# Attention preparation moved to GpSimd and all instruction lists reordered in an eight-core cross-attention and mixture-of-slots kernel

**Profiler page.** The page is one execution under the profiler, slowest core; times in us unless marked ns, Lnnn a source line. Parts: engine busy times, 40 slices in busy tenths (PEclk is TensorE's granted clock), DMA queues, the critical chain, the costliest instruction groups (busy, mean ns, idle before and its releaser), DMA issues.

```text
span 347.9 us, 8664 instructions; the slowest of 8 cores (345.8 to 347.9 us)
## 1 busy us (share of the span) xinstructions
PE 329.2 (95%) x3109; PEld 267.2 (77%) x3109; DVE 283.4 (81%) x522; ACT 267.4 (77%) x603; POOL 274.4 (79%) x299
## 2 busy tenths in 40 slices
PE   7797789999999899998999999999999999999996
PEld 7666468988778467877767878788788788788765
DVE  2889797788997899999898898788879779789613
ACT  1769875789174769999979889988878878878820
POOL 4236489879989957899999999999879788789740
PEclk9989899999999999999999999999999999999999
DMA  6999501131611547997603499290090180180001
GB/s 155 265 206 278 139 8 33 33 62 30 92 33 36 113 95 168 263 246 111 122 20 67 92 263 244 53 253 19 12 254 10 27 246 3 40 237 0 2 2 60
DMA packets 65845, 38.21 MB, mean 110 GB/s; under 512 B 40860, under 2 KB 65239, under 8 KB 65547
## 3 DMA queue, kind: packets, MB, share of 16 engines
q1 hardware_dynamic: 65785, 37.65, 46.2%
q10 hardware_dynamic: 18, 0.00, 0.0%
HBM read 26.53 MB, written 0.52 MB: 78 GB/s over the span
## 4 chain that ended last, share of the span: by engine, by line
PE 63%; POOL 11%; issue 10%; DVE 9%; ACT 4%; DMA 2%; SPq 1%; DVEq 0%; POOLq 0%; ACTq 0%
PE log_ps L1223 22%; PE slot_ps L1240 8%; PE out_ps L1271 5%; POOL r_gate L535 5%; PE misc_ps L1257 3%; PE slot_ps L1183 3%; PE misc_ps L1187 3%; PE slot_ps L1187 3%; PE misc_ps L1183 3%; POOL r_ctx L543 3%; PE out_ps L1120 2%; DMA r_x<-in_x 2%; POOL r_diff L549 2%; PE log_ps L1103 2%; PE log_ps L1165 2%
## 5 line engine op out<-in xcount | busy, mean ns | idle before, releaser
L1223 PE MATMUL log_ps<-r_phi,r_x 128*128 128x256 f16 x1152 | 133.9, 273 | 2.4 <-DVE r_at L984 2.0
L1223 PEld LDWEIGHTS log_ps<-r_phi,r_x 128*128 128x128 f16 x1152 | 112.0, 98 | 18.2 <-issue 4.9
L535 POOL TENSOR_TENSOR r_gate<-r_at 128x512 f32<-128x512 f32 x64 | 81.9, 1283 | 10.4 <-ACT r_at L717 10.1
L968 DVE TENSOR_REDUCE r_attn<-log_ps 128x256 f32<-128x768 f32 x64 | 61.0, 953 | 14.3 <-PE log_ps L1223 13.7
L984 DVE SCALAR_TENSOR_TENSOR r_at<-r_attn,log_ps 128x768 f32<-128x768 f32 x64 | 60.8, 951 | 1.6
L543 POOL TENSOR_TENSOR r_ctx<-r_gate 128x256 f32<-128x256 f32 x64 | 50.8, 798 | 6.0 <-DVE r_ctx L976 4.7
L717 ACT ACTIVATE r_at<-r_at 128x768 f32<-128x768 f32 x64 | 53.0, 830 | 1.0
L549 POOL TENSOR_TENSOR r_diff<-r_cut,r_diff 128x256 f16<-128x256 f32 x64 | 47.7, 752 | 6.6 <-ACT r_diff L739 6.5
L1240 PE MATMUL slot_ps<-r_diff,r_own 128*128 128x256 f16 x384 | 49.6, 273 | 0.5 <-POOL r_diff L549 0.5
L976 DVE SCALAR_TENSOR_TENSOR r_ctx<-r_at,r_ctx 128x256 f32<-128x256 f32 x64 | 42.1, 665 | 6.8 <-ACT r_ctx L731 6.2
L1240 PEld LDWEIGHTS slot_ps<-r_diff,r_own 128*128 128x128 f16 x384 | 37.1, 98 | 7.3 <-POOL r_diff L549 2.0
(11 more groups left out here) (147 smaller groups left out, 590.9 us busy)
## 6 DMA issues: line engine op xcount, KB each, us to landing
r_w<-in_L_ffn_W SPq DMA_DIRECT2D x8, 2048.0 KB, 11.3
r_x<-in_x SPq DMA_DIRECT2D x7, 512.0 KB, 13.5
r_own<-in_L_ffn_phi SPq DMA_DIRECT2D x1, 2048.0 KB, 10.1
r_diff<-in_L_ffn_b SPq DMA_DIRECT2D x32, 64.0 KB, 7.8
r_w<-in_L_xattn_W_qv SPq DMA_DIRECT2D x1, 1024.0 KB, 9.9
r_x<-in_x SPq DMA_DIRECT2D x4, 128.0 KB, 3.0
out<-r_x SPq DMA_DIRECT2D x4, 128.0 KB, 1.8
r_w<-in_ctx SPq DMA_DIRECT2D x1, 308.0 KB
```

Source lines behind the costliest of these rows:

```text
L535: pool.tensor_tensor(pair_sum[:, s % 2], e[:, 0:2], e[:, 2:4], ALU.add).then_inc(pair_ready, 1)
L968: dve.tensor_reduce(top[:, s % 2], diffs_ps[s % 2].rearrange("p b n -> p n b"), AX.X, ALU.max).then_inc(diff_top, 1)
L1223: last = pe.matmul(diffs_ps[s % 2][:, b - 1], dxt[:, g, xs, t, h], phh[:, ws, h, c * CW:c * CW + CW], start=(n == 0 and h == 0), stop=(n = ...
```

**Starting point.**

- time, median of 3 runs: 352.6 us (351.85 to 352.84)
- profiled execution: its own time: 349.84 us
- its span on the slowest core: 347.9 us (cores 345.8 to 347.9)
- TensorE (PE) busy: 329.2 us, 95%
- VectorE (DVE) busy: 283.4 us, 81%
- ScalarE (ACT) busy: 267.4 us, 77%
- GpSimd (POOL) busy: 274.4 us, 79%
- granted TensorE clock, mean of the cores: 0.985 to 1.0

**Task.**

```python
w1, w2, w3 = (w_sim[:d], w_sim[d:2 * d], w_sim[2 * d:])
Sim = (encoder_hc @ w1)[:, :, None] + (decoder_hq @ w2)[:, None, :] + jnp.einsum('bid,bjd->bij', encoder_hc * w3, decoder_hq) + b_sim[0]
A = jax.nn.softmax(Sim, axis=2)
hq_hat = jnp.einsum('bij,bjd->bid', A, decoder_hq)
Batt = jax.nn.softmax(jnp.max(Sim, axis=2), axis=1)
hc_bar = jnp.einsum('bi,bid->bd', Batt, encoder_hc)[:, None, :]
feats = jnp.concatenate([encoder_hc, hq_hat, encoder_hc * hq_hat, encoder_hc * hc_hat], axis=-1)
hcq = feats @ W_qv + b_qv
...
logits = jnp.einsum('bmd,dnp->bmnp', x, phi)
dispatch = jax.nn.softmax(logits, axis=0)
combine = jax.nn.softmax(logits.reshape(bsz, m, n * p), axis=-1).reshape(bsz, m, n, p)
slots = jnp.einsum('bmd,bmnp->bnpd', x, dispatch)
y = jnp.einsum('bnpd,nde->bnpe', slots, W) + b[None, :, None, :]
out = jnp.einsum('bnpd,bmnp->bmd', y, combine)
...
x = x + _L0_xattn_ref(_layernorm(x, axis=-1), ctx_1024, ...)
x = x + _L0_ffn_ref(_layernorm(x, axis=-1), ...)
```

**Modification.** GpSimd instead of VectorE makes the similarity weights (`sim_weights`) and the low halves of the context (`context_low`) and of a block of value weights (`w3_low`). For the first three attention groups (`SOFT = 3`), ScalarE writes the exponentials to SBUF (`attn32`) and no longer back into PSUM, VectorE makes only the reciprocal, and GpSimd multiplies and makes the low half; the next similarity waits then for the exponentials alone. The bias is added to the value weights by a product over 128 rows, 127 of them zero, in place of one row. There are 22 `warm` calls in place of 16. The call lists of all five engines are ordered anew, and the last eight of the 64 steps have lists of their own.

```diff
+SOFT = 3
...
+        attn32 = r_attn[:, 0:GT * J].rearrange("p (t j) -> p t j", t=GT)
...
+        bqv_rows = r_diff[:, 0:D]
         bqv_row = r_diff[0:1, 0:D]
...
             load_first(0); load_first(1); load_first(2); load_first(3); load_context(); load_x(1); load_wqv()
-            load_x(2); load_x(3); load_x(4); load_x(5); load_x(6); place_context(); turn_attn(0); load_phi()
-            turn_attn(1); place_values(); load_x(7); turn_attn(2); turn_attn(3); turn_attn(4); turn_attn(5)
-            turn_xn2(0); turn_attn(6); turn_xn2(1); turn_attn(7); turn_x1(2, 0); turn_x1(2, 1); turn_x1(4, 0)
-            turn_x1(3, 0); turn_x1(3, 1); turn_x1(4, 1); turn_x1(6, 0); turn_x1(6, 1); turn_x1(5, 0); turn_x1(5, 1)
+            load_x(2); load_x(3); load_x(4); load_x(5); load_x(6); place_context(); turn_attn(0); load_x(7)
+            place_values(); turn_attn(1); load_phi(); turn_attn(2); turn_attn(4); turn_attn(3); turn_attn(5)
+            turn_attn(6); turn_xn2(0); turn_xn2(1); turn_x1(2, 0); turn_attn(7); turn_x1(3, 0); turn_x1(2, 1)
...
+            pool.memset(bqv_rows, 0.0).then_inc(bqv_zero, 1)
...
+            def attn_scale(g):
+
+                pool.wait_ge(sim_inverse, g + 1)
+                pool.tensor_tensor(attn32, attn32, sim_inv.unsqueeze(2).broadcast_to([P, GT, J]), ALU.mult).then_inc(attn_even, 1)
+
+            def attn_low(g):
+                pool.wait_ge(attn_hi, g + 1)
+                pool.tensor_tensor(attn_cut[:, g % 2, :, 2 * J:3 * J], attn32, attn_cut[:, g % 2, :, 0:J],
+                                   ALU.subtract).then_inc(attn_ready, 1)
+
...
+            def context_low():
+                pool.wait_ge(hq_hi, 1)
+                pool.tensor_tensor(hq_low, hq, hqh[0:J, HI], ALU.subtract).then_inc(hq_lo, 1)
+
+            def w3_low():
+                pool.wait_ge(w3_hi, 1)
+                pool.tensor_tensor(w3h[:, LO], wqv[:, 2 * H:3 * H], w3h[:, HI], ALU.subtract).then_inc(w3_lo, 1)
+
+            def sim_weights():
+
+                pool.wait_ge(hqt_ready, 1)
+                pool.wait_ge(wsim_set, 1)
+                for h in range(H):
+                    last = pool.tensor_scalar(simw32[:, h], hqt[:, h], wsim[:, 2, h:h + 1], wsim[:, 0, h:h + 1],
+                                             ALU.mult, ALU.add)
+                link(last)
+                link(pool.tensor_copy(simwh[:, HI], simw32))
+                pool.tensor_tensor(simwh[:, LO], simw32, simwh[:, HI], ALU.subtract).then_inc(simw_ready, 1)
 
             def weights_low(turn):
...
-            root(0, 0); root(0, 1); root(0, 2); root(0, 3); root(0, 4); sum_x(0); root(0, 5); root(0, 6); gated_low(0)
-            sum_x(1); phi_low(0); phi_low(1); gated_low(1); sum_x(2); root(0, 7); phi_low(2); gated_low(2); sum_x(3)
-            root(1, 0); phi_low(3); gated_low(3); sum_x(4); root(1, 1); gated_low(4); root(1, 2); sum_x(5); less(2)
...
+            root(0, 0); root(0, 1); sim_weights(); context_low(); root(0, 2); attn_scale(0); root(0, 3); attn_low(0)
+            root(0, 4); sum_x(0); attn_scale(1); w3_low(); root(0, 5); attn_low(1); root(0, 6); attn_scale(2)
+            gated_low(0); sum_x(1); attn_low(2); root(0, 7); gated_low(1); phi_low(0); sum_x(2); phi_low(1); root(1, 0)
+            gated_low(2); sum_x(3); phi_low(2); phi_low(3); gated_low(3); sum_x(4); root(1, 1); root(1, 2)
+            gated_low(4); sum_x(5); less(2); gated_low(5); sum_x(6); root(1, 3); gated_low(6); root(1, 4); sum_x(7)
...
+            act.wait_ge(bqv_zero, 1)
             act.dma_start(bqv_row, b_qv.rearrange("(a d) -> a d", a=1)).then_inc(small_in, 16)
...
             def attn_exp(g):
 
                 act.wait_ge(sim_top, g + 1)
+                if 0 < g < SOFT:
+                    act.wait_ge(attn_ready, g)
+                if g == SOFT:
+                    act.wait_ge(attn_even, g)
+                to = attn32 if g < SOFT else sims
                 for i in range(GT):
                     t = g * GT + i
-                    last = act.activation(sims[:, i], sims[:, i], ACT.Exp, bias=neg_sim[:, t:t + 1], accum_out=sim_sum[:, i:i + 1])
+                    last = act.activation(to[:, i], sims[:, i], ACT.Exp, bias=neg_sim[:, t:t + 1], accum_out=sim_sum[:, i:i + 1])
                 last.then_inc(sim_exp, 1)
 
...
                     act.wait_ge(at_in[g - 2], 16)
                 act.activation(attn_cut[:, g % 2, :, 0:2 * J].rearrange("p t (c j) -> p t c j", c=2),
-                               sims.unsqueeze(2).broadcast_to([P, GT, 2, J]), ACT.Copy).then_inc(attn_hi, 1)
+                               (attn32 if g < SOFT else sims).unsqueeze(2).broadcast_to([P, GT, 2, J]), ACT.Copy).then_inc(attn_hi, 1)
...
-            context_copy(); hq_high(); norm_x(0); x_high(0, 1); x_high(0, 0); norm_x(1); attn_exp(0); x_high(1, 1)
-            x_high(1, 0); attn_high(0); norm_x(2); norm_x(3); x_high(2, 1); w3_high(); x_high(2, 0); attn_exp(1)
...
+            norm_x(0); context_copy(); x_high(0, 1); norm_x(1); x_high(0, 0); hq_high(); x_high(1, 1); x_high(1, 0)
+            attn_exp(0); norm_x(2); attn_high(0); context_high(); w3_high(); x_high(2, 1); x_high(2, 0); attn_exp(1)
+            norm_x(3); row_exp(0); attn_high(1); norm_x(4); x_high(3, 1); x_high(3, 0); attn_exp(2); gated_high(0)
+            norm_x(5); wx_high(0); x_high(4, 0); attn_exp(3); x_high(4, 1); attn_high(2); attn_high(3); row_exp(1)
...
-            def sim_weights():
-
-                dve.wait_ge(hqt_ready, 1)
-                dve.wait_ge(wsim_set, 1)
-                for h in range(H):
-                    last = dve.tensor_scalar(simw32[:, h], hqt[:, h], wsim[:, 2, h:h + 1], wsim[:, 0, h:h + 1],
-                                             ALU.mult, ALU.add)
-                link(last)
-                link(dve.tensor_copy(simwh[:, HI], simw32))
-                dve.tensor_tensor(simwh[:, LO], simw32, simwh[:, HI], ALU.subtract).then_inc(simw_ready, 1)
-
...
-            def context_low():
-                dve.wait_ge(hq_hi, 1)
-                dve.tensor_tensor(hq_low, hq, hqh[0:J, HI], ALU.subtract).then_inc(hq_lo, 1)
-
...
-            def w3_low():
-                dve.wait_ge(w3_hi, 1)
-                dve.tensor_tensor(w3h[:, LO], wqv[:, 2 * H:3 * H], w3h[:, HI], ALU.subtract).then_inc(w3_lo, 1)
-
...
+            def attn_inverse(g):
+
+                dve.wait_ge(sim_exp, g + 1)
+                dve.reciprocal(sim_inv, sim_sum).then_inc(sim_inverse, 1)
+
             def attn_low(g):
                 dve.wait_ge(attn_hi, g + 1)
+                if g == SOFT:
+                    dve.wait_ge(attn_ready, g)
                 dve.tensor_tensor(attn_cut[:, g % 2, :, 2 * J:3 * J], sims, attn_cut[:, g % 2, :, 0:J], ALU.subtract).then_inc(attn_ready, 1)
...
-            stats_x(0); wsim_copy(); stats_x(1); context_row(); sim_weights(); x_low(0, 1); x_low(0, 0); context_low()
-            sim_most(0); stats_x(2); attn_divide(0); stats_x(3); attn_low(0); x_low(1, 1); x_low(1, 0); stats_x(4)
-            stats_x(5); sim_most(1); batch_top_local(0); x_low(2, 1); x_low(2, 0); row_cut(0); attn_divide(1)
...
+            stats_x(0); stats_x(1); wsim_copy(); x_low(0, 1); context_row(); x_low(0, 0); stats_x(2); sim_most(0)
+            stats_x(3); attn_inverse(0); x_low(1, 0); x_low(1, 1); stats_x(4); stats_x(5); sim_most(1)
+            batch_top_local(0); x_low(2, 1); values_low(); row_cut(0); attn_inverse(1); stats_x(6); x_low(2, 0)
+            gate(0, 1); gate(0, 0); sim_most(2); row_copy(0); x_low(3, 1); bar(0); x_low(3, 0); attn_inverse(2)
...
-                    pe.matmul(hw_ps[b], ones[0:1, 0:J], bqv_row, start=False, stop=True).then_inc(hw_done, 1)
+                    pe.matmul(hw_ps[b], ones[:, 0:J], bqv_rows, start=False, stop=True).then_inc(hw_done, 1)
...
+                elif g <= SOFT:
+                    pe.wait_ge(sim_exp, g)
...
-            warm(0); warm(1); turn_wsim(); warm(2); warm(3); warm(4); warm(5); warm(6); turn_context(); warm(7)
-            warm(8); context_row(); warm(9); warm(10); warm(11); warm(12); turn_x(0, 0); turn_x(0, 1); warm(13)
-            warm(14); similarity(0); turn_x(1, 0); turn_x(1, 1); values(); turn_x(2, 0); turn_x(2, 1); similarity(1)
-            warm(15); spread_top(0); turn_x(3, 1); hat(0, 0); turn_x(3, 0); similarity(2); batch_row(0); hat(0, 1)
...
+            warm(0); warm(1); warm(2); warm(3); turn_wsim(); warm(4); warm(5); warm(6); warm(7); warm(8); warm(9)
+            turn_context(); warm(10); warm(11); turn_x(0, 1); context_row(); warm(16); warm(17); warm(12); turn_x(0, 0)
+            warm(13); warm(14); turn_x(1, 1); warm(15); warm(18); similarity(0); turn_x(1, 0); values(); turn_x(2, 1)
+            similarity(1); turn_x(2, 0); spread_top(0); warm(19); hat(0, 1); hat(0, 0); turn_x(3, 1); batch_row(0)
+            similarity(2); turn_x(3, 0); turn_row(0); warm(20); warm(21); similarity(3); turn_x(4, 1); hat(1, 1)
```

(95 more changed lines are left out.)

106 lines of the change are left out of this document (43 added, 63 removed).

**Predicted.** Bound in the first 50 us by a chain through VectorE as much as TensorE. Idle 3.5 us and clock 1 us gained, later start 1.5 us and filler 0.5 us lost: 352.6 - 2.5 = 350.1 us, range 346.5 to 353.6 us.

**Outcome.** The kernel now needs 0.68% less time.

The changed kernel took 349.09 us (median of 7 runs, 348.63 to 350.82), beside 352.6 us before. The ratio is 0.9932, with a 95% interval from 0.9904 to 0.9959, so about 0.7% or 2.4 us less; the two medians alone lie 3.5 us apart, but the kernel before scatters from 350.1 to 353.2 us. Five executions of all the kernels told of here fell into a slower state of the chip (368 to 376 us), and the times of the experiments are medians of the others.

A forecast was written before the change was run, and what follows sets the result against it.

The forecast's parts named there:

- the middle and tail at zero: From 50 us on, the reordered lists change only the order: worth zero, give or take 1.5 us.
- 3.5 us of idle time closed in the front: First 50 us: about 3.5 of 7.5 us TensorE idle close, since similarities 1 to 3 skip waiting for low halves.
- The clock: First 50 us: TensorE's clock gives back about 1 us of the 1.5 us or so lost in two dips.
- its two dips: Two 10 us stretches in the first 50 us, granted clock 0.86 and 0.83, said to cost about 1.5 us.
- 0.5 us of filler: Extra filler calls on TensorE in the front: about 0.5 us of them on the path, a cost.
- GpSimd's similarity weights: At the start, after GpSimd's root near 13.8 us: about 4 us in several passes, ready near 18 us.
- the first similarity at about 1.5 us later: At the start, first similarity then at 16.65 us: begins some 1.5 us later, a cost.
- GpSimd was to gain about 11 us of work: First 50 us: GpSimd takes the moved passes at about 2.13 us per 1024 columns, about 11 us.
- VectorE was to lose 6 to 7 us: First 50 us: VectorE sheds attention passes, similarity weights and two low halves, roughly 6 to 7 us.
- The feared way to a slower kernel: Front: GpSimd delays later groups, first `hat` 3 us later, no idle closes; near 354.5 us; any slower outcome had 0.19.

**Why the time was right and the steps were not.**

**Main cause.** The gain of the change is that of the reordered lists behind the attention layer. With those lists alone, and nothing moved, the kernel took 349.0 us (ratio to the kernel before 0.9933), the same as with the whole change (349.09 us, 0.9932). From the last product of the attention layer to the end it went from 233.0 to 230.6 us. With the moved work, the filler, the bias and the new order of the attention layer alone (the "front") it took 352.72 us and was slower (1.0039, interval 1.0013 to 1.0064). The two halves do not simply add: the front cost 0.4% with the old later lists and nothing with the new ones.

**The forecast time.** 350.1 us were forecast, 2.5 us less, with a range of 346.5 to 353.6 us; 349.09 us were measured, and 0.9932 x 352.6 = 350.2 us. The number held by luck: the sum behind it put the whole gain in the front, and a gain of the same size came from the part that it had at zero.

**The failed step: the middle and tail at zero.** They were said to be worth nothing, give or take 1.5 us, since TensorE hardly idles from 50 us on. They were worth 2.4 us. TensorE had room there: it idled 8.4 us behind the attention layer on every core before, and 6.5 to 6.6 us with the new later lists alone. On the slowest core it was busy 38.34 and 39.25 of 40 us from 140 and 180 us, and 19.51 of 20 us from 320 us, 2.9 us idle together, behind chains that ran through GpSimd, VectorE and ScalarE. With the whole change it was 39.58, 39.42 and 20.00 us.

**The other failed step: 3.5 us of idle time closed in the front.** The forecast had similarities 1 to 3 no longer wait for the attention's low half. The front as a whole did bring something: the first product of the attention's output (`mix`) came at 42.1 us in place of 44.3 us (medians). It was lost again within the attention layer, whose last core ended at 116.0 us, 1.2 us later than before. The reason is the order in which two engines reach one instruction. VectorE's 512-column subtraction of the combined weights takes 0.68 us where nothing holds it; where it begins during a 1024-column instruction of GpSimd it ends 0.55 us behind that instruction. On five of eight cores it started within 0.1 us behind the beginning of GpSimd's 2.12 us sum and lasted 2.62 us; TensorE waited 2.1 us for it, and on four of these cores its clock was then at half speed for 3.4 us. A second such subtraction went from 0.68 us to 2.33 to 2.59 us on all cores, and TensorE waited 1.1 to 1.5 us. With GpSimd's sum held until the first subtraction was done the kernel took 346.52 us, and with both held 344.15 us, a ratio of 0.9798. Adding two waits to GpSimd's list is worth 4.7 us by the ratios, twice the change. The collision is not new: the kernel before has its first form on all eight cores (1.68 to 2.51 us), and there one hold brought 346.36 us in place of 349.0 us with the later lists the same. The forecast took VectorE's load off without asking when the moved load would run. Nor was the moved work alone worth the 3.5 us: with both collisions out, but the filler and bias of before, the new front took 346.54 us, no less than the 346.36 us of the old front with one hold.

**The clock.** It was said that the clock would give back about 1 us of the 1.5 us that its two dips cost, for 0.5 us of filler. The dips were read too small: granted clocks of 0.86 and 0.83 over 10 us each are 2.8 and 3.4 us at half speed, which cost up to 3.1 us where TensorE is busy. In the slowest core's trace the clock gave back nothing: 0.86 and 0.83 in two stretches before, 0.85 and 0.83 after, since the second dip follows the collision's wait. Other cores did gain: a mean clock of 0.998 or more stood in 27 of 56 core spans of the changed kernel, and in 24 of 168 of the kernel before in the later sessions. Once the collisions are out, taking the six filler calls and the 128-row bias away made the kernel 2.4 us slower (346.54 us for 344.15 us; 2.1 us by the ratios), and 3 of 32 core spans kept the full clock in place of 19. So the effect was there, larger than forecast, and the collision hid it on the slowest core. Not all of it is shown to be the clock: six half-speed stretches more on eight cores, of 3.4 us each, are at most 1.3 us per core (an estimate), and about 1 us of the loss lay behind the attention layer. The Trainium skill, "TensorE: Matmul & The Clock Gate", section "What's actually happening", says that the throttled clock is the default and that activity releases it; the traces agree in that the half-speed stretches at 43 us stand right behind a wait of 2.1 us and are missing behind one of 0.5 us, though one core had the long wait and kept the full clock.

**What held.** GpSimd's similarity weights were put at about 4 us and the first similarity at about 1.5 us later: 3.75 us, and 1.1 us in the medians (17.3 for 16.2 us). GpSimd was to gain about 11 us of work: 13.0 us. VectorE was to lose 6 to 7 us: by the durations before, 6.8 us of work were taken from it, but its busy time fell only 1.7 us. Some 1.5 us of the difference are its four subtractions of combined weights (6.79 us in place of 5.25 us), since an instruction that is held by GpSimd counts as busy; 3.0 us are three other groups of its passes that took longer, for which no cause was shown. The feared way to a slower kernel, GpSimd's passes delaying later groups, was not what cost the front its gain.

**What stays open.** Whether the filler or the bias keeps the clock, and why the part behind the attention layer was 1 us longer without them, wasn't tried. Nor was the moved work tried in the old order, so its share of the front is not known. The new front with the old later lists is slower than both old; in its trace the slowest core ended the attention layer no later than before (114.1 us, against 112.8 to 114.8 us), and then took 237.0 us in place of 233.0 us, with a wait of 2.7 us on a late transpose and a half-speed stretch behind it. Why the transpose came late was not tested.

**What to carry to other kernels.**

Before moving work from VectorE to GpSimd, list VectorE's instructions that read two SBUF operands and stand on TensorE's path, and see which GpSimd instruction can be running when each of them begins. A wait that makes GpSimd begin afterwards cost it about 1 us off the path here, and two such waits were worth 4.7 us, twice the change. On eight cores compare all cores: a race that goes one way on three cores and the other on five shows as a spread, and only the slowest counts. And where TensorE is busy 38.3 of 40 us, the missing 1.7 us are there for a better order, even if the page rounds it to nine tenths.

**What the runs showed of the hardware.**

- A VectorE subtraction of two SBUF operands (128 x 512) that takes 0.68 us ended 0.55 us behind the GpSimd instruction (128 x 1024) that was running when it began. It lasted 2.62 us when a sum of 2.12 us had begun 0.04 us earlier, and 0.85 us when the GpSimd instruction had 0.30 us left. The profile shows the held time as busy, not as a wait.
- When VectorE was first, by 0.02 us, it took 0.68 us and GpSimd's sum 2.66 us in place of 2.12 us. This was the second subtraction, on core 2 of the kernel with one hold:

```profile
58.84 0.68 DVE L981 TENSOR_TENSOR r_w<-r_w 128x512 f16<-128x512 f32 x1
58.86 2.66 POOL L517 TENSOR_TENSOR r_w<-r_xt 128x1024 f32<-128x1024 f16 x1 [0.17 <-POOL r_w L522]
```

- One such wait reached further than its length: a TensorE wait of 2.1 us was followed on four of five cores by 3.4 us at half clock. In the changed kernel core 3 with it and core 6 without it ended 5.3 us apart (346.5 and 341.2 us), of which 1.5 us stood at the first similarity already.
- GpSimd took 753 ns for a 128 x 308 product against VectorE's 487 ns, 2.13 us for 128 x 1024, and 1.04 us for the power on 128 x 4.
